# Attention scores from two float32r parts of q and k, with score and maximum matmuls on alternating halves of the PE array

### Which function is being tuned?

```python
x = x + 0.5 * ffn(layernorm(x))           # 4-bit weights, hidden size 1376, silu(a) * b
x = x + attn(layernorm(x))
x = x + 0.5 * ffn(layernorm(x))

def attn(h):                              # bitnet_linear: h @ sign(w).T * scale, nan_to_num
    q, k, v = (bitnet_linear(h, w, s) for w, s in ...)
    scores = einsum('bhqd,bhkd->bhqk', q, repeat(k, 4)) / sqrt(16)
    out = einsum('bhqk,bhkd->bhqd', softmax(scores), repeat(v, 4))
    return bitnet_linear(out, o_weight, o_scale)
```

### What does the change do?

q and k are split into a float32r high and low part, and a score is the sum of three products of parts over 48 rows and two rows for the maximum, 50 in all. The operands of even groups lie in partitions 0 to 49, those of odd groups in 64 to 113. Since the maximum units belong to the next group, score and maximum matmuls read different halves, and they alternate in TensorE's order. One GpSimd and one ScalarE step per projection unit and two VectorE steps per split maximum go.

```diff
 # projections
-        parts = [sb(f"parts{i}", [P, 3, TT], BF16) for i in range(PRING)]
+        parts = [sb(f"parts{i}", [P, 2, TT], F32R) for i in range(PRING)]
...
-            def third_part(at):                          # GpSimd
...
-                nc.gpsimd.tensor_tensor(parts[u % PRING][:, 2, :], rest[u % 2][:, :], parts[u % PRING][:, 1, :],
-                                        ALU.subtract).then_inc(part3_done, 1)
...
-                nc.vector.scalar_tensor_tensor(rest[u % 2][:, :], fin[u % 3][:, :], HD ** -0.5 if u < DC else 1.0,
-                                               parts[u % PRING][:, 0, :], ALU.mult, ALU.subtract).then_inc(rest_done, 1)
+                nc.vector.scalar_tensor_tensor(parts[u % PRING][:, 1, :], fin[u % 3][:, :], HD ** -0.5 if u < DC else 1.0,
+                                               parts[u % PRING][:, 0, :].bitcast(F32), ALU.mult, ALU.subtract).then_inc(lo_done, 1)
...
-            def second_part(at):                         # ScalarE
...
-                nc.scalar.copy(parts[u % PRING][:, 1, :], rest[u % 2][:, :]).then_inc(part2_done, 1)
...
 # attention
-PARTS_OF_BLOCK = ((0, 0), (0, 1), (1, 0), (1, 1), (0, 2), (2, 0))
+PARTS_OF_BLOCK = ((0, 0), (0, 1), (1, 0))
 NBLK = len(PARTS_OF_BLOCK)
-SROWS = NBLK * HD
-MAXROW = SROWS
+QROWS = NBLK * HD
+MAXROW = QROWS
+SROWS = QROWS + 2
+TILE_ROWS = 64
...
-        qst = [sb(f"qst{i}", [P, HALVES, REP, TT], BF16) for i in range(2)]
-        kst = [sb(f"kst{i}", [P, SEQ], BF16) for i in range(2)]
+        qall, kall = sb("qst", [P, HALVES, REP, TT], F32R), sb("kst", [P, SEQ], F32R)
+        base_of = lambda i: i * TILE_ROWS
+        qall_words, kall_words = qall.bitcast(F32), kall.bitcast(F32)
+        q_rows = lambda i, n: qall[base_of(i):base_of(i) + n]
+        k_rows = lambda i, n: kall[base_of(i):base_of(i) + n]
...
             for i in range(2):
+                sp.wait_ge(rows_set, i + 1)
                 load_k(i, i)
...
-                nc.gpsimd.memset(qst[i][MAXROW:P, :, :, :], 0.0).then_inc(rows_set, 1)
-                nc.gpsimd.memset(kst[i][MAXROW:P, :], 1.0).then_inc(rows_set, 1)
+                nc.gpsimd.memset(kall_words[base_of(i) + 32:base_of(i) + TILE_ROWS, :], 1.0).then_inc(rows_set, 1)
...
-                if stage == 1:
-                    last = nc.vector.tensor_tensor(mrest[:, :], m, parts[:, 0, :], ALU.subtract)
-                if stage == 2:
-                    last = nc.vector.tensor_copy(parts[:, 1, :], mrest[:, :])
-                if stage == 3:
-                    last = nc.vector.tensor_tensor(parts[:, 2, :], mrest[:, :], parts[:, 1, :], ALU.subtract)
+                    last = nc.vector.tensor_tensor(parts[:, 1, :], m, parts[:, 0, :].bitcast(F32), ALU.subtract)
...
+            def max_half(g, i, k, j, half):
+
+                t, h = j // REP, j % REP
+                if half == 0:
+                    max_waits(g, i, k, j)
+                last = nc.tensor.matmul(max_bank[j % 2][:, half * TT:(half + 1) * TT],
+                                        q_rows(i, QROWS)[:, t // SUB, h, t % SUB * P:(t % SUB + 1) * P],
+                                        k_rows(i, QROWS)[:, half * TT:(half + 1) * TT], start=True, stop=True)
+                if half == HALVES - 1:
+                    last.then_inc(max_ready, 1)
...
-                nc.tensor.matmul(bank_of(s, wide), kst[i][:, kt * P:(kt + 1) * P], qst[i][:, half, h, :],
+                nc.tensor.matmul(bank_of(s, wide), k_rows(i, SROWS)[:, kt * P:(kt + 1) * P], q_rows(i, SROWS)[:, half, h, :],
                                  start=True, stop=True).then_inc(s_ready, 1)
...
             def quad(g, i, k, n, unit, first=False):
...
                 scores(g, i, n, 0)
+                unit(0, 0)
                 scores(g, i, n, 1)
+                unit(0, 1)
                 if n == 1:
                     pe.wait_ge(v_ready[i], 16 * (k + 1))
                 if n >= 1:
                     values(g, i, n - 1)
                 elif not first:
                     values(g - 1, 1 - i, NQ - 1)
                 scores(g, i, n, 2)
+                unit(1, 0)
                 scores(g, i, n, 3)
-                unit(0)
-                unit(1)
+                unit(1, 1)
...
-            pe.wait_ge(rows_set, 4)
             for n in range(HEAD):
-                def unit(v):
-                    for j in range(BESIDE):
-                        max_unit(0, 0, 0, FIRST + (2 * n + v) * BESIDE + j)
+                def unit(v, half):
+                    max_unit(0, 0, 0, FIRST + (2 * n + v) * BESIDE + half)
                 quad(0, 0, 0, n, unit, True)
```

More of the change, by code:

```diff
@@ L665, in projections @@
         neg = [sb(f"neg{i}", [P, TT], F32) for i in range(2)]
-        rest = [sb(f"rest{i}", [P, TT], F32) for i in range(2)]
-        parts = [sb(f"parts{i}", [P, 3, TT], BF16) for i in range(PRING)]
+        parts = [sb(f"parts{i}", [P, 2, TT], F32R) for i in range(PRING)]
         vt = sb("vt", [P, NKV, SUB, 2 * HD], F32)
@@ L675, in projections @@
         signs_ready, mask_ready, pool_cleaned, cleaned = (S(n) for n in ("signs_ready", "mask_ready", "pool_cleaned", "cleaned"))
-        part1_done, rest_done, part2_done, part3_done = (S(n) for n in ("part1_done", "rest_done", "part2_done", "part3_done"))
+        hi_done, lo_done = S("hi_done"), S("lo_done")
         v_placed, v_stored, ones_set = S("v_placed"), S("v_stored"), S("ones_set")
@@ L703, in main @@
                 for u in range(NQK):
-                    sp.wait_ge(part3_done, NQK * t + u + 1 + FREE)
+                    sp.wait_ge(lo_done, NQK * t + u + 1 + FREE)
                     dst, row = (qparts, b * D + u * P) if u < DC else (kparts, b * KVD)
                     sp.dma_start(dst[:, bass.ds(row, P), cols].rearrange("a r t -> r a t"),
-                                 parts[u % PRING][:, :, :]).then_inc(parts_stored[u % PRING], 16)
+                                 parts[u % PRING][:, :, :].bitcast(F32)).then_inc(parts_stored[u % PRING], 16)
                     if u == 0 and has_load:
@@ L746, in rstd_of @@
                 rstd_on_pool(nc, chain, mv, ve, rstd, tmp, W["neg_half"], rstd_ready)
-            def third_part(at):
[L749 to L752, removed]
-                nc.gpsimd.tensor_tensor(parts[u % PRING][:, 2, :], rest[u % 2][:, :], parts[u % PRING][:, 1, :],
-                                        ALU.subtract).then_inc(part3_done, 1)
             def main(t, has_prev, has_next):
@@ L759, in main @@
                     nc.gpsimd.tensor_tensor(fin[u % 3][:, :], fin[u % 3][:, :], neg[u % 2][:, :], ALU.add).then_inc(pool_cleaned, 1)
-                    third_part(behind(t, u, 3, has_prev))
                     if u == 0 and has_next:
                         rstd_of(t + 1)
[L764 to L768, removed]
+            for signal in (pool_cleaned, rstd_ready):
                 pool.sem_inc(signal, FREE)
             all_tiles(pool, main)
-            drain()
         @block.vector
@@ L802, in signs @@
                 else:
-                    dve.wait_ge(rest_done, NQK * t + (u - 1 if u < 2 else u - 2) + FREE)
+                    dve.wait_ge(lo_done, NQK * t + (u - 1 if u < 2 else u - 2) + FREE)
                 dve.wait_ge(cleaned, UNITS * t + u - 1 + FREE)
@@ L816, in keep_finite, with low_part @@
                 nc.vector.copy_predicated(fin[u % 3][:, :], mask, raw[u % 3][:, :]).then_inc(cleaned, 1)
-            def take_rest(at):
+            def low_part(at):
                 if at is None or at[1] == V:
@@ L821, in take_rest @@
                 t, u = at
-                dve.wait_ge(part1_done, NQK * t + u + 1)
-                dve.wait_ge(part3_done, NQK * t + max(u - 1, 0) + FREE)
-                nc.vector.scalar_tensor_tensor(rest[u % 2][:, :], fin[u % 3][:, :], HD ** -0.5 if u < DC else 1.0,
-                                               parts[u % PRING][:, 0, :], ALU.mult, ALU.subtract).then_inc(rest_done, 1)
+                dve.wait_ge(hi_done, NQK * t + u + 1)
+                nc.vector.scalar_tensor_tensor(parts[u % PRING][:, 1, :], fin[u % 3][:, :], HD ** -0.5 if u < DC else 1.0,
+                                               parts[u % PRING][:, 0, :].bitcast(F32), ALU.mult, ALU.subtract).then_inc(lo_done, 1)
             def main(t, has_prev, has_next):
@@ L829, in main @@
                     signs(t, u)
-                    take_rest(behind(t, u, 2, has_prev))
+                    low_part(behind(t, u, 2, has_prev))
                     keep_finite(behind(t, u, 1, has_prev))
@@ L841, in drain @@
                 for step in range(UNITS, UNITS + 2):
-                    take_rest(behind(NT - 1, step, 2, True))
+                    low_part(behind(NT - 1, step, 2, True))
                     keep_finite(behind(NT - 1, step, 1, True))
-            for signal in (v_scaled, cleaned, rest_done, xn_ready):
+            for signal in (v_scaled, cleaned, lo_done, xn_ready):
                 dve.sem_inc(signal, FREE)
@@ L862, in scale, with high_part_of @@
```

(56 more changed lines are left out.)

### What did one profiled run look like?

How to read it: one execution, slowest core, us unless ns; L and a number is a source line. 1 busy time by engine, 2 the same in 40 slices (tenths; PEclk the granted TensorE clock), 3 DMA queues, 4 the chain that set the end, 5 groups by cost and what they waited for, 6 DMA issues and landing times. The chain is left out here.

```text
span 1880.0 us, 26687 instructions
## 1 busy us (share of the span) xinstructions
PE 1680.1 (89%) x8268; PEld 944.5 (50%) x8268; DVE 1087.9 (58%) x1439; ACT 804.5 (43%) x1445; POOL 179.0 (10%) x184
## 2 busy tenths in 40 slices
PE   4499999999643699999999999999996499999998
PEld 3388888887321023333333333333325388888886
DVE  8622323231798688888888888888837722222211
ACT  5511111111333067777777777777781011111111
POOL 6000000000456100000000000000005500000000
PEclk9699999999766599999999999999998799999999
DMA  4200101010232201111111111111014500101010
GB/s 132 74 18 1 67 0 67 0 67 8 85 103 89 65 10 31 30 30 30 30 30 30 30 30 30 30 30 30 22 29 144 175 1 0 67 1 66 4 41 23
DMA packets 86527, 82.26 MB, mean 44 GB/s; under 512 B 32017, under 2 KB 62929, under 8 KB 86353
## 3 DMA queue, kind: packets, MB, share of 16 engines
q1 hardware_dynamic: 86480, 81.67, 14.1%
HBM read 54.50 MB, written 26.74 MB: 43 GB/s over the span
## 5 line engine op out<-in xcount | busy, mean ns | idle before, releaser
L1098 DVE TENSOR_REDUCE at_negmax<-at_max 128x1 f32<-128x1024 f32 x512 | 608.3, 1215 | 133.8 <-PE at_max L1215 126.8
L1180 ACT ACTIVATE at_prob<-at_s 128x512 f32<-128x512 f32 x990 | 538.3, 596 | 190.7 <-PE at_s L1245 190.7
L522 DVE TENSOR_TENSOR ffn_h<-ffn_sil,ffn_up 128x512 f32<-128x512 f32 (+1 forms) x88 | 60.6, 688 | 484.8 <-ACT ffn_sil L558 484.8
L1215 PE MATMUL at_max<-at_kst,at_qst 96*128 96x512 bf16 x1024 | 276.2, 391 | 40.9 <-DMA at_qst<-qparts 33.6
L1245 PE MATMUL at_s<-at_qst,at_kst 128*128 128x512 bf16 x990 | 308.3, 386 | 1.7 <-ACT at_prob L1180 1.6
L589 PE MATMUL ffn_up<-ffn_xT_hi,up_hi 128*128 128x512 f32 (+1 forms) x704 | 278.2, 395 | 2.8 <-DVE ffn_xT_lo L512 2.8
L589 PE MATMUL ffn_up<-ffn_xT_lo,up_hi 128*128 128x512 f32 (+1 forms) x704 | 278.3, 395 | 0.0
L589 PE MATMUL ffn_up<-ffn_xT_hi,up_lo 128*128 128x512 f32 (+1 forms) x704 | 277.4, 394 | 0.0
L1255 PE MATMUL at_o<-at_prob,at_vst 128*32 128x512 f32 x2048 | 273.6, 606 | 3.5 <-ACT at_prob L1180 0.6
L558 ACT ACTIVATE ffn_sil<-ffn_up 128x512 f32<-128x512 f32 (+1 forms) x88 | 52.7, 598 | 493.7 <-PE ffn_up L589 493.6
L1245 PEld LDWEIGHTS at_s<-at_qst,at_kst 128*128 128x128 bf16 x990 | 77.0, 97 | 309.8 <-ACT at_prob L1180 279.7
(11 more groups left out here) (138 smaller groups left out, 1350.5 us busy)
## 6 DMA issues: line engine op xcount, KB each, us to landing
at_qst<-qparts SPq DMA_DIRECT2D x192, 64.0 KB, 2.2
xin<-x SPq DMA_DIRECT2D x8, 1024.0 KB, 6.8
qparts<-qkv_parts SPq DMA_DIRECT2D x16, 384.0 KB, 2.5
xin<-in_x SPq DMA_DIRECT2D x4, 1024.0 KB, 7.4
ffn_xres<-in_x SPq DMA_DIRECT2D x4, 1024.0 KB, 5.3
attn_out<-at_out SPq DMA_DIRECT2D x16, 256.0 KB, 2.6
op_res<-x SPq DMA_DIRECT2D x16, 256.0 KB, 2.8
x<-op_res SPq DMA_DIRECT2D x16, 256.0 KB, 2.0
```

The costliest lines, as they stand in the source:

```text
L522: nc.vector.tensor_tensor(h[0:n], sil[0:n], up_bank[m % 2][1][0:n, :], ALU.mult).then_inc(b_read, 1)
L1098: nc.vector.tensor_reduce(negmax[half][:, col:col + 1], max_bank[j % 2][:, :], AX.X, ALU.max, negate=True).then_inc(max_read, 1)
L1180: nc.scalar.activation(prob[n % 2][:, h, :], bank_of(s, wide), ACT.Exp).then_inc(exp_done, 1)
L1215: last = nc.tensor.matmul(max_bank[j % 2][:, half * TT:(half + 1) * TT], qst[i][0:SROWS, t // SUB, h, t % SUB * P:(t % SUB + 1) * P], kst[ ...
```

### How long did it take before?

| what | value |
|---|---|
| median of 3 runs | 1882.34 us (1881.65 to 1884.82) |
| span of the profiled execution | 1880.0 us |
| TensorE matmuls, weight loads | 1680.1 us busy (89%), 944.5 us (50%) |
| VectorE, ScalarE, GpSimd | 1087.9 us (58%), 804.5 us (43%), 179.0 us (10%) |
| 500 to 600 us (projections) | TensorE 47.29, VectorE 92.73, ScalarE 35.85, GpSimd 56.43 us busy, granted clock 0.70 |
| 900 to 1000 us (attention) | TensorE 99.65, VectorE 83.67, ScalarE 74.56 us busy, granted clock 1.00 |
| maximum reductions (L1098) | 512 instructions, 608.3 us busy |
| exponentials (L1180) | 990 recorded, 538.3 us busy |

### What did the forecast say?

It took a ring of waits between TensorE and ScalarE in the attention as the bound. 1882 us plus 67 for the longer ring minus 31 given back made 1918 us, 1850 to 1958 in 8 of 10.

### Did it help?

The edit cost 3.1% of the run time.

The changed kernel took 1946.65 us (median of 4 runs, 1923.21 to 1948.9) against 1881.99 us (4 runs): slower, ratio 1.0311, 95% interval 1.0256 to 1.0365.

What follows compares the result with a forecast made beforehand.

Steps and rivals of the forecast that it cites:

- a ring of waits: Attention, one awaited score load to the next: 2.84 us and about 0.05 us of hand-over, said to set the step.
- running maxima beside scores: Attention: the four maximum matmuls lie outside the waits, in ScalarE's shadow, so pairing them with scores removes little.
- The ring grows by 0.28 us: Attention: about 240 steps each longer by 0.28 us, 67 us more in all.
- 0.09 for the second score's load: Attention: the float32r weight load of the second score matmul grows by about 0.09 us over bf16.
- The second term: Attention: the maximum's load, between second score and value matmuls, delays its matmul by about 0.19 us.
- The output transposes: Attention: 0.60 us twice per group, expected to fall into TensorE's new slack, some 12 us back, an estimate.
- Without the GpSimd subtraction: Projections: the predicated copy falls from 1.45 to 0.73 us without it, 20 x 0.7 = 14 us back.
- smaller loads and a shorter chain: Attention's start and projections' end: half the loads and two links fewer, some 5 us back, an estimate.
- 31 us of gifts: Transposes, predicated copy and the attention's earlier start together: 31 us given back.
- The rival with only the gifts: Attention: half-array loads hide, the maximum adds nothing to the waits; 1855 us. No chance of its own; faster had 0.38.

### Why was the prediction right?

The prediction was 1918 us, 1850 to 1958 in 8 of 10, with a chance of 0.56 for slower; the measured time is 1946.65 us against 1881.99 us. The main cause is the one it named: float32r weight loads stand in a ring of waits between TensorE and ScalarE. The attention works through 16 groups (one key/value head with its four query heads) of 16 quads (four score matmuls, their exponentials, four value matmuls). With the same order and the same halves but bf16 parts the kernel took 1869.11 us and a group 47.32 us, against 47.33 us before the change; with float32r a group takes 50.84 us. Over the 14 regular groups that is 49 of the 65 us.

- *TensorE looks full, but a ring sets the step, and running maxima beside scores saves nothing in it.* Right. The ring is load, second score, value matmuls, third score, two exponentials: 2.88 us with bf16, 3.10 with float32r. Maxima paired with scores gave 47.32 us a group in bf16, unpaired ones in the kernel before 47.33; with float32r, paired or put at the quad's end, it was 50.84 and 50.80 us.
- *The ring grows by 0.28 us: 0.09 for the second score's load and 0.19 for the maximum's load behind it.* The sum came near by luck; of its parts only the first held. The second term was wrong: score and maximum loads of different halves start within 0.01 us of each other, and with the maxima put at the quad's end, so that none stands between score and value matmuls, the step from load to value matmuls stayed at 0.43 us (0.32 before). In its place stands a load that the prediction passed over, that of the third score, behind the value matmuls: from its matmul to its exponential it is 0.53 us, against 0.43 before and 0.42 with bf16 parts in the same order and halves. Measured: 0.11 + 0.10 = 0.21 us; 16 quads x 14 groups x 0.21 = 47 us of the 49.
- *The output transposes fall into TensorE's new slack: 12 us back.* No gain came of it. One of the two per group did hide (value matmuls at 941.25 and 944.35 us around it, 3.10 us, as in a ring without it; before, 922.70 and 925.96, 3.26 us). But in three quads of each group the maxima belong to the same group as the scores, so both use the same half and run in turn. The timeline of the changed kernel in such a quad:

```profile
1425.33 0.50 PE L1226 MATMUL at_s<-at_qst,at_kst 50*128 50x512 f32 x1
...
1425.67 0.39 PE L1183 MATMUL at_max<-at_kst,at_qst 48*128 48x512 f32 x1
...
1425.90 0.40 PE L1226 MATMUL at_s<-at_qst,at_kst 50*128 50x512 f32 x1
...
1426.14 0.40 PE L1183 MATMUL at_max<-at_kst,at_qst 48*128 48x512 f32 x1
```

  They start one after another, 0.34, 0.23 and 0.24 us apart. From one quad's value matmuls to the next, those three took 3.32, 3.32 and 3.87 us (from 908.99 to 919.50 us), the last with the other transpose. Beyond its 16 rings a group takes 1.2 us before (47.33 - 16 x 2.88) and 1.2 us after (50.84 - 16 x 3.10), so what one transpose gave back these quads took.
- *Without the GpSimd subtraction the predicated copy halves, and the attention starts sooner: 19 us back, 14 of them from the copy.* Right but for a size: the copy's median fell from 1450 to 732 ns, and the last copy started at 594.6 instead of 608.0 us, 13.4 us earlier (the first had started 2.0 us earlier already). No run removes the subtraction alone. The first maximum came 14.6 us earlier, so the stretch from the last copy to it, where smaller loads and a shorter chain were to give 5 us, gave 1.2.
- *Missing from the sum: the clock.* It stayed at the lower of its two levels, 1.2 GHz, until about 695 us in the attention's first groups (before: 659 us), and fell to it again in the last group, where it had stayed at 2.4 GHz before. A kernel that differs only in one fill, which starts its attention 3.0 us later, took 1927.4 us; it spent 11 us less from the first maximum matmul to the first group's output and 12 us less in the last group, where it kept 2.4 GHz. One of the changed kernel's own four runs took 1923.21 us at a higher mean clock (0.953 against 0.935). What decides the level stays open. The Trainium skill, "TensorE: Matmul & The Clock Gate" (What's actually happening), says that the default state is throttled and that activity releases the throttle; here the trace agrees only in part, since TensorE had matmuls in its records for 18.96 of 20 us from 660 to 680 us and was still granted 0.50.

The ledger of the two traces: 49 us of ring, some 23 us of clock, 7.5 us more in the first and last group that the later start does not take off (5.6 and 1.9 us, of which no run shows the cause), 14.6 us back before the attention. Against these the prediction had 67 us for the ring and 31 us of gifts, and nothing for the clock and the 7.5 us. That its total came within 29 us is in part luck, since a ring 18 us too dear stood against 46 us left out or given back too freely. The rival with only the gifts was put at 1855 us, though 1882 - 31 is 1851.

### What carries over to other kernels?

Before work is taken off an engine that looks full, follow one buffer's ring of waits through the timeline: here what ran in another engine's shadow was worth nothing (47.33 and 47.32 us a group), and what stood between an awaited result and the next was paid in full, once for each of two loads per quad (0.11 and 0.10 us). Before matmuls are paired on two halves of the array, check for every step that their operands lie in different halves; here they did not in three quads of sixteen. When a kernel moves by a few per cent, compare the granted clock of each stretch before a cause is named.

### What did the runs show of the hardware?

- A weight load of 128 columns took 0.18 us in float32r and 0.09 us in bf16, over about 50 rows; the 128-row loads of the feed-forward took 186 ns in float32r, and the bf16 loads of the kernel before, over 128 rows, 0.10 us, so the rows made no difference here. The Trainium skill, "TensorE: Matmul & The Clock Gate" (Weight-path perf modes), lets its fast weight load apply to types other than FP32; the trace fits if float32r counts as FP32.
- Matmuls on two halves of the array started together: both of a pair at 902.36 us, and two pairs 0.34 us apart (903.79 and 904.13 us), where four on one half took 0.81 us from the first start to the last (1425.33 to 1426.14 us). The Trainium skill, "TensorE: Matmul & The Clock Gate" (Part 3: Packing small matmuls — row/col tiling), describes this overlap for different row groups, and the trace agrees.
- The clock stayed at 0.50 for long while TensorE had an instruction in it nearly all the time: until about 695 us in the changed kernel (18.96 of 20 us busy from 660 to 680 us), and until about 916 us in the profiled run of the kernel with the maxima put at the quad's end, some 300 us after its attention began (20.00 of 20 us busy from 660 to 680, 680 to 700 and 700 to 720 us).
